# An LSTM step reordered: gates in two banks per half, the forget gate first, c by a scan, x's share from stacked bf16 parts

## The chip, the cores and the metric

The kernel runs on one core of one Trainium2 chip. Its time is the device time of one execution in microseconds, the median of several runs. The profile comes from one further execution. Its engines are TensorE (PE, its weight loads apart as PEld), VectorE (DVE), ScalarE (ACT), GpSimd (POOL) and SyncE (SP), which issues DMAs.

## The reference

Four residual stages work on x of shape 4 x 1024 x 512. The second and the fourth are LSTM layers and are what the change touches. The first masks x by a threshold; the third is a gated cumulative sum; both stay as they are.

```python
xW = einsum('ntd,dg->ntg', x, Wx) + b          # b: 4*512
def step(carry, xw_t):
    prev_h, prev_c = carry
    a = xw_t + prev_h @ Wh                     # 4 x 2048, gates i, f, o, g
    i, f, o = sigmoid of a[:, 0:512], a[:, 512:1024], a[:, 1024:1536]
    g = tanh(a[:, 1536:])
    next_c = f * prev_c + i * g
    next_h = o * tanh(next_c)
# 1024 steps; h0 is cond_1024, c0 is 0; x = x + hs
```

## The kernel before

The function lstm is called once for each layer; names of its tiles begin with p_ in the first and q_ in the second. It keeps weights and x on the core. A loop on each engine runs 128 rounds of U = 8 steps. Engines pass work on by semaphores alone, in the order that is written out for each.

h has 4 rows (the batch) of 512 units. The units are split in two halves, A (chunks 0 and 1 of 128 units) and B (chunks 2 and 3). H holds h times 2^12 as two fp16 parts in 8 columns, w16 holds Wh as two fp16 parts. TensorE keeps the 8 columns of H as stationary operand in one of four column tiles of 32 (j), so that four matmuls with the weights of four sets of units run side by side. h_product makes four such matmuls of 256 columns. Half A's four gates of 8 groups of 32 columns lie in the bank PA, half B's in PB.

In a step TensorE waits for h_a (half A's h), multiplies it into PA and partly into PB, waits for h_b, completes PA (gates_a), then PB (gates_b). After VectorE has emptied a bank, the seed puts x's share of the next step into it: three matmuls over the full array that pick 4 of 32 rows of the bf16 parts XP by the selection matrix SEL. Between the two seeds stands a piece of the x product for the next round (fp32, 4 matmuls of 256 columns).

VectorE turns a bank's columns into units on partitions by 32 x 32 transposes into GT, in three pieces (g; i and f; o), adds the two parts (both_parts), multiplies (i, f) with (g, c) in one instruction, adds for c, and makes h by three products. ScalarE makes tanh g, sigmoid i and f, sigmoid o and tanh c for each half. Once in 8 steps VectorE adds the bias to the x product (L586) and splits it into three bf16 parts with ScalarE (L530, L534, L434, L437). GpSimd adds the 8 finished h to x (L350), and VectorE waits for that before it overwrites HH.

Of the kernel before, what the change touches and what calls it, by code (L numbers as in the profile page):

```python
# [14 lines left out]
BF16 = mybir.dt.bfloat16  # L15
# [6 lines left out]
P = 128  # L22
NC = D // P
Q = 32
# [8 lines left out]
EARLY = 3  # L33
# [8 lines left out]
W_TOP = 2.0 ** 14  # L42
# [3 lines left out]
class Sems:  # L46
# [5 lines left out]
    def __getitem__(self, n):  # L52
        return self.h[n]

# [192 lines left out]
def lstm(nc, m, tag, x_all, weights, wh, b, wh_there, rounds=ROUNDS, also_load=()):  # L247
# [6 lines left out]

    with ExitStack() as ctx:
        s = Sems(nc, ctx, tag, "bias exponent usual xr high rest mid low parts seeded sel0 sel1 sel amaxk amax amaxall rcp sc hi lo xc xw zero next "
                               "gates_a trg_a trif_a tr_a preg_a pre_a preo_a if_a ig_a c_a tc_a hi_a h_a "
                               "gates_b trif_b tr_b pre_b preo_b if_b ig_b c_b tc_b hi_b h_b xadd "
                               + " ".join(f"wh{k}" for k in range(wh_there, NC)))
        sbt = lambda n, shape, dt=F32: ctx.enter_context(nc.sbuf_tensor(tag + n, shape, dt))  # L260
        pst = lambda n: ctx.enter_context(nc.psum_tensor(tag + n, [P, 512], F32))
        H = sbt("H", [P, 2, NC, 2 * B], F16)
        HH = sbt("HH", [P, U, NC * B])
        XC = sbt("XC", [P, NC, UB])
        XR = sbt("XR", [P, NG * Q])
        bias = sbt("bias", [P, NG * Q])
        XM = sbt("XM", [P, 2, NG * Q], BF16)
        XP = sbt("XP", [P, 3, NG * Q], BF16)
        SEL = sbt("SEL", [P, U, NJ, Q], BF16)
# [5 lines left out]
        outv, amax, amaxall, e2, rcp, sc, inv = (sbt(n, [P, 1]) for n in ("outv", "amax", "amaxall", "e2", "rcp", "sc", "inv"))  # L275
        PA, PB, PX = pst("PA"), pst("PB"), pst("PX")


        PREG, PRE, PREB, GC, TC = pst("PREG"), pst("PRE"), pst("PREB"), pst("GC"), pst("TC")
        wide = lambda a: a.rearrange("p g n -> p (g n)")  # L280

        class Group:


            def __init__(self, name, chunk, col, pre_g, pre_if):
                self.chunks = slice(chunk, chunk + NF)
                self.cols = slice(chunk * B, (chunk + NF) * B)
                m = NF * B
                self.pre_g, self.pre_if = pre_g[:, 0:m], pre_if[:, 0:2 * m]
                self.pre_o = sbt("PREO" + name, [P, m])  # L290
                self.g_and_c = GC[:, col:col + 2 * m]
                self.g, self.c = self.g_and_c[:, 0:m], self.g_and_c[:, m:]
                self.tanh_c = TC[:, col:col + m]
                self.ifo = sbt("IFO" + name, [P, 3 * m])
                self.i_f, self.o = self.ifo[:, 0:2 * m], self.ifo[:, 2 * m:]
                self.igfc = sbt("IGFC" + name, [P, 2 * m])

        first = Group("A", 0, 0, PREG, PRE)
        second = Group("B", NF, 4 * NF * B, PREB, PREB[:, NF * B:])
# [4 lines left out]
        by_unit = lambda a: a.rearrange("p (c b) -> p c b", b=B)  # L304

# [5 lines left out]
        @block.sync  # L311
        def _(sp):
            for k in range(wh_there, NC):
                load_weight(stage, wh, sp, s[f"wh{k}"], [k])
            with nc.allow_non_contiguous_dma(reason="the bias of a column tile's units, on each of its rows"):
                for j in range(NJ):
                    v = b.rearrange("(o g c j i) -> j o g c i", o=1, g=4, j=NJ, i=Q)[j]
                    rows = bias[Q * j:Q * (j + 1), :].rearrange("p (g c i) -> p g c i", c=NF, i=Q)
                    for at, gates, units in in_chip_order():
                        n = gates.stop - gates.start  # L320
                        for c in range(NF):
                            sp.dma_start(rows[:, at // NF:at // NF + n, c, :],
                                         v[:, gates, units.start + c, :].broadcast_to([Q, n, Q])).then_inc(s["bias"], 16)
            for dst, src in also_load:
                sp.dma_start(dst, src).then_inc(s["next"], 16)
            if also_load:
                sp.wait_ge(s["next"], 16 * len(also_load))

        @block.gpsimd
        def _(pool):  # L330
            nc.gpsimd.memset(HH[:], 0.0).then_inc(s["xadd"], 1)
            nc.gpsimd.tensor_copy(XC[:], xt[:, :, 0:UB]).then_inc(s["xc"], 1)  # L332
            nc.gpsimd.memset(SEL[:], 0.0).then_inc(s["sel0"], 1)
            pool.wait_ge(s["sel0"], 1)
            nc.gpsimd.affine_select(out=SEL[:, :, :, 0:B], in_=SEL[:, :, :, 0:B], compare_op=ALU.not_equal, fill=1.0, base=0,
                                    pattern=[[-B, U], [-Q, NJ], [-1, B]], channel_multiplier=1).then_inc(s["sel1"], 1)
            pool.wait_ge(s["amax"], 1)
            nc.gpsimd.partition_all_reduce(amaxall[:], amax[:], P, bass.bass_isa.ReduceOp.max).then_inc(s["amaxall"], 1)
            pool.wait_ge(s["xw"], 1)
            nc.gpsimd.tensor_copy(XC[:], xt[:, :, UB:2 * UB]).then_inc(s["xc"], 1)  # L340
            with pool.Fori(0, rounds) as r:
                pool.wait_ge(s["xw"], r + 2)
                for c in range(NC):
                    last = nc.gpsimd.tensor_copy(XC[:, c, :], x_all[:, bass.ds(r * UB + (c * XCOLS + 2 * UB), UB)])
                last.then_inc(s["xc"], 1)
                pool.wait_ge(s["h_a"], r * U + (U + 1))
                pool.wait_ge(s["h_b"], r * U + (U + 1))
                for c in range(NC):
                    here = xt[:, c, bass.ds(r * UB, UB)].rearrange("p (u b) -> p u b", b=B)
                    last = nc.gpsimd.tensor_tensor(here, here, HH[:].rearrange("p u (c b) -> p u c b", b=B)[:, :, c, :], ALU.add)  # L350
                last.then_inc(s["xadd"], 1)

        @block.tensor
        def _(pe):
            def x_product(n):
                k, half = divmod(n, 2)
                lo, hi = half * (NG // 2), (half + 1) * (NG // 2)
                for j in range(NJ):
                    last = nc.tensor.matmul(PX[Q * j:Q * j + UB, lo * Q:hi * Q], XC[:, k, :], tile_cols(wx_sb, k, j, lo, hi),  # L359
# [3 lines left out]
            def seed(u, bank, lo, hi):  # L363
                for i in range(3):
                    last = nc.tensor.matmul(bank[:, 0:(hi - lo) * Q], SEL[:, u].rearrange("p j m -> p (j m)"), XP[:, i, lo * Q:hi * Q],  # L365
                                            start=(i == 0), stop=False, skip_group_check=True)
                return last

            def h_product(u, k, part, bank, lo, hi):
                for j in range(NJ):  # L370
                    last = nc.tensor.matmul(bank[Q * j:Q * j + 2 * B, 0:(hi - lo) * Q], H[:, u % 2, k, :],  # L371
                                            w16[:, part, k, j, lo * Q:hi * Q], start=False,
                                            stop=(k == NC - 1 and part == 1), skip_group_check=True)
                return last

            pe.wait_ge(s["xc"], 1)
            for n in range(U):
                last = x_product(n)
            wh_arrived(pe)
            for k in range(NC):  # L380
                for j in range(NJ):
                    last = nc.tensor.matmul(PX[Q * j:Q * j + B, :], m.cond[:, k, :], tile_cols(stage, k, j, 0, NG),
                                            start=False, stop=True, skip_group_check=True)
            last.then_inc(s["xw"], 1)
            pe.wait_ge(s["lo"], NC * NJ)
            pe.wait_ge(s["hi"], NC)
            pe.wait_ge(s["sel"], 1)
            pe.wait_ge(s["parts"], 1)
            pe.wait_ge(s["low"], 1)
            seed(0, PA, 0, GA)  # L390
            seed(0, PB, GA, NG)
            pe.wait_ge(s["xc"], 2)
            for n in range(EARLY):
                x_product(n)
            first_half = [(k, part) for k in range(NF) for part in range(2)]
            second_half = [(k, part) for k in range(NF, NC) for part in range(2)]
            in_between = first_half[:2]
            with pe.Fori(0, rounds) as r:
                for u in range(U):
                    now = pe.snap(r * U + (u + 1))  # L400
# [6 lines left out]
                    for k, part in second_half:  # L407
# [472 lines left out]
```

## Time and profile before

| | us |
|---|---|
| median of 3 runs (8653.25 to 8656.25) | 8654.77 |
| span of the profiled execution | 8652.0 |
| first layer's loop (219.30 to 4163.30) | 3944.0 |
| second layer's loop (4679.20 to 8623.20) | 3944.0 |
| all the rest of the span | 764.0 |

The page gives busy time for each engine. Matmuls overlap one another, so a busy TensorE need not be at its limit. A row of a timeline says when an instruction starts, how long it takes, and in brackets how long its engine stood idle before and what ended that.

### The profile page before, as it was taken

The numbers are of one execution on the slowest core, as the hardware profiler recorded it, in microseconds if no ns is written. First come the engines' busy times: TensorE is split into PE (matmuls) and PEld (weight loads), VectorE is DVE, ScalarE is ACT, GpSimd is POOL, SyncE is SP. The second block draws the span as 40 slices with busy tenths as digits, with TensorE's granted clock in tenths as the row PEclk, the third lists the DMA queues.
The fourth block names the chain that finished last, engine by engine and source line by source line (L and its number), as shares of the span: only waits on it lengthen the run. The fifth ranks groups of instructions, "written<-read, shape, count | busy, mean of one in ns | idle before, by whom it ended". The sixth has DMA issues, their size and how long they took to land. (4 is left out here: it accounts for less than half of the span.)

```text
span 8652.0 us, 400132 instructions
## 1 busy us (share of the span) xinstructions
PE 7642.7 (88%) x161068; PEld 4218.0 (49%) x161068; DVE 6743.4 (78%) x44271; ACT 3536.3 (41%) x17511; POOL 569.1 (7%) x2117
## 2 busy tenths in 40 slices
PE   1899999999999999999984999999999999999998
PEld 1455555555555555555432555555555555555555
DVE  7777777777777777777677777777777777777777
ACT  4344444444444444444443444444444444444443
POOL 4000000000000000000011000000000000000000
PEclk5999999999999999999997999999999999999999
DMA  2000000000000000000001000000000000000001
GB/s 94 0 0 0 0 0 0 0 0 0 0 0 0 0 0 0 0 0 0 0 0 41 0 0 0 0 0 0 0 0 0 0 0 0 0 0 0 0 0 39
DMA packets 36420, 37.71 MB, mean 4 GB/s; under 512 B 10272, under 2 KB 26656, under 8 KB 36384
## 3 DMA queue, kind: packets, MB, share of 16 engines
q1 hardware_dynamic: 36384, 37.25, 1.3%
q8 instruction: 20, 0.33, 0.0%
q14 instruction: 16, 0.13, 0.0%
HBM read 28.85 MB, written 8.39 MB: 4 GB/s over the span
## 5 line engine op out<-in xcount | busy, mean ns | idle before, releaser
L371 PE MATMUL q_PA<-scratch,q_H 128*8 128x256 f16 x32768 | 1250.5, 273 | 39.2
L371 PE MATMUL p_PA<-scratch,p_H 128*8 128x256 f16 x32768 | 1251.2, 273 | 38.2
L371 PE MATMUL p_PB<-scratch,p_H 128*8 128x256 f16 x32768 | 1250.8, 273 | 0.0
L371 PE MATMUL q_PB<-scratch,q_H 128*8 128x256 f16 x32768 | 1250.2, 273 | 0.0
L555 DVE STREAM_TRANSPOSE p_GT<-p_PA 128x64 f32<-128x64 f32 (+1 forms) x3072 | 706.9, 255 | 506.3 <-PE p_PA L371 465.3
L555 DVE STREAM_TRANSPOSE q_GT<-q_PA 128x64 f32<-128x64 f32 (+1 forms) x3072 | 707.5, 255 | 504.9 <-PE q_PA L371 464.1
L371 PEld LDWEIGHTS p_PA<-scratch,p_H 128*8 128x8 f16 x32768 | 614.6, 85 | 587.2 <-DVE p_H L577 520.0
L371 PEld LDWEIGHTS q_PA<-scratch,q_H 128*8 128x8 f16 x32768 | 614.0, 85 | 588.1 <-DVE q_H L577 521.4
L371 PEld LDWEIGHTS p_PB<-scratch,p_H 128*8 128x8 f16 x32768 | 796.6, 87 | 98.7
L371 PEld LDWEIGHTS q_PB<-scratch,q_H 128*8 128x8 f16 x32768 | 796.0, 87 | 99.1
L365 PE MATMUL p_PA<-p_XP,p_SEL 128*128 128x256 bf16 x3075 | 512.5, 275 | 306.8 <-DVE p_GT L555 289.3
L365 PE MATMUL q_PA<-q_XP,q_SEL 128*128 128x256 bf16 x3075 | 512.4, 275 | 305.6 <-DVE q_GT L555 289.9
L359 PE MATMUL p_PX<-xb,p_XC 128*32 128x256 f32 x8280 | 663.2, 393 | 103.2 <-POOL p_XC L332 103.2
L359 PE MATMUL q_PX<-xa,q_XC 128*32 128x256 f32 x8280 | 661.5, 392 | 74.6 <-POOL q_XC L332 74.6
L555 DVE STREAM_TRANSPOSE q_GT<-q_PB 128x64 f32<-128x64 f32 (+1 forms) x3072 | 667.4, 253 | 6.1 <-POOL xb L350 6.1
L555 DVE STREAM_TRANSPOSE p_GT<-p_PB 128x64 f32<-128x64 f32 (+1 forms) x3072 | 666.2, 252 | 6.8 <-POOL xa L350 6.6
L469 ACT ACTIVATE p_GC<-p_PREG 128x8 f32<-128x8 f32 x1024 | 165.9, 162 | 1215.9 <-DVE p_PREG L558 1215.5
L469 ACT ACTIVATE q_GC<-q_PREG 128x8 f32<-128x8 f32 x1024 | 165.9, 162 | 1214.8 <-DVE q_PREG L558 1214.4
L365 PE MATMUL p_PB<-p_XP,p_SEL 128*128 128x256 bf16 x3075 | 514.7, 276 | 6.5 <-DVE p_GT L555 6.5
L365 PE MATMUL q_PB<-q_XP,q_SEL 128*128 128x256 bf16 x3075 | 514.7, 276 | 6.0 <-DVE q_GT L555 6.0
L365 PEld LDWEIGHTS p_PA<-p_XP,p_SEL 128*128 128x128 bf16 x3075 | 218.3, 97 | 612.7 <-DVE p_GT L555 502.2
L365 PEld LDWEIGHTS q_PA<-q_XP,q_SEL 128*128 128x128 bf16 x3075 | 218.2, 97 | 611.3 <-DVE q_GT L555 502.5
(181 smaller groups left out, 11583.5 us busy)
## 6 DMA issues: line engine op xcount, KB each, us to landing
scratch<-in_x_dram SPq DMA_DIRECT2D x8, 1024.0 KB, 5.3
out_dram<-xa SPq DMA_DIRECT2D x16, 512.0 KB, 5.9
xb<-in_L_cond_Wx_dram SPq DMA_DIRECT2D x8, 384.0 KB, 7.1
xb<-in_L_cond_Wh_dram SPq DMA_DIRECT2D x8, 384.0 KB, 7.2
xa<-in_L_cond_Wx_dram SPq DMA_DIRECT2D x8, 384.0 KB, 5.9
xa<-in_L_cond_Wh_dram SPq DMA_DIRECT2D x8, 384.0 KB, 5.9
xb<-in_L_cond_Wx_dram SPq DMA_DIRECT2D x8, 128.0 KB, 6.8
xb<-in_L_cond_Wh_dram SPq DMA_DIRECT2D x8, 128.0 KB, 7.1
```

What stands on the lines that cost most here:

```text
L359: last = nc.tensor.matmul(PX[Q * j:Q * j + UB, lo * Q:hi * Q], XC[:, k, :], tile_cols(wx_sb, k, j, lo, hi), start=(n == 0), stop=(n == U - ...
L365: last = nc.tensor.matmul(bank[:, 0:(hi - lo) * Q], SEL[:, u].rearrange("p j m -> p (j m)"), XP[:, i, lo * Q:hi * Q], start=(i == 0), stop ...
L371: last = nc.tensor.matmul(bank[Q * j:Q * j + 2 * B, 0:(hi - lo) * Q], H[:, u % 2, k, :], w16[:, part, k, j, lo * Q:hi * Q], start=False, s ...
L469: nc.scalar.activation(first.g, first.pre_g, ACT.Tanh, scale=scale)
L555: return nc.vector.transpose(wide(GT[:, lo:hi, :]), bank[:, (lo - start) * Q:(hi - start) * Q])
```

## The change

The weights, the x product and the order of units stay. What differs:

- Each half has two PSUM banks, bank_q for g and i and bank_f for f and o. g's weights and bias are doubled, so that one tanh with half the scale gives tanh g and tanh of i/2. sigmoid i is (tanh(i/2) + 1)/2, so the kernel keeps 2c. A scan over 32 columns (add, then multiply, 4 columns for each unit and row) makes 2c = (g)(tanh(i/2) + 1) + f (2c) from operands laid out with ones and zeros.
- TensorE's order is f of A, then g and i of A, f of B, then the rest, o last. 16 matmuls have 128 or 64 columns each instead of 256. tf_a and tf_b are waits for the transposes of f, since o is written into the same bank.
- The seed is one matmul for each column tile and bank over 99 stacked rows: three bf16 parts of x's share (32 rows each) and three of the bias. SyncE moves the parts there by 12 DMAs for each 8 steps, into one of two buffers.
- x's share is split on ScalarE out of PSUM (three copies), while TensorE takes each part off the bank by a product with a negative identity (take_off). VectorE's three passes go.
- HH, XC, XP and the x bank have two buffers. The loop's body holds two rounds (v = 0, 1), 16 steps, and runs 64 times.

```diff
-W_TOP = 2.0 ** 14
+W_TOP = 2.0 ** 13
...
+                for buf in range(2):
+                    for j in range(NJ):
+                        sp.dma_start(XP[PARTS * UB + part:PARTS * UB + part + 1, buf, j, :], XS[j:j + 1, part, :]).then_inc(s["biasp"], 16)
...
+            with sp.Fori(0, ROUNDS // 2) as r:
+                for v in range(2):
+                    sp.wait_ge(s["seeded"], now)
+                    for part, made in enumerate(("xhi", "xmid", "xlo")):
+                        sp.wait_ge(s[made], now)
+                        for j in range(NJ):
+                            sp.dma_start(XP[part * UB:(part + 1) * UB, 1 - v, j, :], XS[Q * j:Q * (j + 1), part, :]).then_inc(s["xp"], 16)
...
+            def take_off(buf, part):
+                for j in range(NJ):
+                    last = nc.tensor.matmul(PX[buf][Q * j:Q * (j + 1), :], NEG[:, Q * j:Q * (j + 1)], XS[:, part, :],
+                                            start=False, stop=True, skip_group_check=True)
+            def seed(u, buf, bank, cols):
+                for j in range(NJ):
+                    last = nc.tensor.matmul(bank[Q * j:Q * j + 2 * B, 0:(hi - lo) * Q], SEL[0:SEED_ROWS, u, :],
+                                            XP[0:SEED_ROWS, buf, j, lo * Q:hi * Q], start=True, stop=False, skip_group_check=True)
...
-                    pe.wait_ge(s["h_a"], now)
-                    for k, part in first_half:
-                        h_product(u, k, part, PA, 0, GA)
-                    for k, part in in_between:
-                        h_product(u, k, part, PB, GA, NG)
-                    pe.wait_ge(s["h_b"], now)
...
+                        pe.wait_ge(st["h_a"], now)
+                        h_product(u, first, first.bank_f, 0, first.fo)
+                        h_product(u, first, first.bank_q, 0, first.q)
+                        h_product(u, first, second.bank_f, 0, second.fo)
+                        pe.wait_ge(st["h_b"], now)
+                        h_product(u, second, first.bank_f, 0, first.f).then_inc(st["f_a"], 1)
+                        h_product(u, second, first.bank_q, 0, first.q).then_inc(st["q_a"], 1)
+                        h_product(u, second, second.bank_f, 0, second.f).then_inc(st["f_b"], 1)
+                        h_product(u, second, second.bank_q, 0, second.q)
+                        pe.wait_ge(st["tf_a"], now)
+                        h_product(u, second, first.bank_f, NF, first.o).then_inc(st["o_a"], 1)
+                        h_product(u, first, second.bank_q, 0, second.q).then_inc(st["q_b"], 1)
+                        pe.wait_ge(st["tf_b"], now)
+                        h_product(u, second, second.bank_f, NF, second.o).then_inc(st["o_b"], 1)
+                        last = x_product(buf, (u + AHEAD) % U)
...
+                        pe.wait_ge(st["tq_a"], now)
+                        seed(nxt, at, first.bank_q, first.q)
+                        pe.wait_ge(st["to_a"], now)
+                        seed(nxt, at, first.bank_f, first.fo)
...
+            def new_c(half):
+                return nc.vector.tensor_tensor_scan(half.scanned, half.first, half.second, 0.0, ALU.add, ALU.mult)
```

VectorE's new order in a step, with ScalarE's results that it waits for in brackets: transposes of f_a and q_a; sum for f of A; transpose of f_b; sum for g and i of A; transpose of o_a; forget (f times 2c) of A [sf_a]; sum for f of B; sum for o of A; new_c of A [sq_a]; transposes of q_b and o_b; sum for g and i of B; whole_h and high_h of A [so_a, t_a]; forget of B [sf_b]; sum for o of B; low_h of A; new_c of B [sq_b]; whole_h and high_h of B [so_b, t_b]; low_h of B. In u = 2 and 3 the take_off stands behind the x product on TensorE; the seeds of half B wait for tq_b and to_b. ScalarE does for each half sigmoid f, tanh of g and i, sigmoid o, tanh c, and in steps 2, 3 and 4 of a round first a copy of a part of x.

## Rows read from the trace of the kernel before

**Rows 1.** The profile's page, its span and the engines.
```profile
span 8652.0 us, 400132 instructions
...
PE 7642.7 (88%) x161068; PEld 4218.0 (49%) x161068; DVE 6743.4 (78%) x44271; ACT 3536.3 (41%) x17511; POOL 569.1 (7%) x2117
```

**Rows 2.** Busy time by stretch, the two layers' loops; the columns are named.
```profile
core 0: us, PE busy (x) PEld busy (x) DVE busy (x) ACT busy (x) POOL busy (x), PEclk, DMA share, GB/s
...
219.30:4163.30 3944.00, 3609.31 (x79880) 2007.07 (x79872) 3095.93 (x21888) 1599.42 (x8576) 196.72 (x1020) 1.00 0.00 0
...
4679.20:8623.20 3944.00, 3608.17 (x79880) 2005.70 (x79872) 3097.57 (x21888) 1600.94 (x8576) 196.89 (x1020) 1.00 0.00 0
```

**Rows 3.** Timeline of VectorE over one step, and ScalarE's last instruction: start, duration.
```profile
229.34 0.45 DVE L555 STREAM_TRANSPOSE p_GT<-p_PA 128x64 f32<-128x64 f32 x2 [0.72 <-PE p_PA L371]
229.72 0.15 DVE L558 TENSOR_TENSOR p_PREG<-p_GT 128x8 f32<-128x8 f32 x1
229.83 0.18 DVE L558 TENSOR_TENSOR p_PRE<-p_GT 128x16 f32<-128x16 f32 x1
...
230.36 0.24 DVE L555 STREAM_TRANSPOSE p_GT<-p_PB 128x64 f32<-128x64 f32 x1
230.53 0.15 DVE L566 TENSOR_TENSOR p_GC<-p_IGFCA 128x8 f32<-128x8 f32 x1
...
231.62 0.17 DVE L566 TENSOR_TENSOR p_GC<-p_IGFCB 128x8 f32<-128x8 f32 x1
...
231.83 0.16 ACT L482 ACTIVATE p_TC<-p_GC 128x8 f32<-128x8 f32 x1 [0.27 <-DVE p_GC L566]
...
232.03 0.16 DVE L570 TENSOR_TENSOR p_HH<-p_IFOB,p_TC 128x8 f32<-128x8 f32 x1 [0.23 <-ACT p_TC L482]
232.10 0.15 DVE L571 SCALAR_TENSOR_TENSOR p_H<-p_IFOB,p_TC 128x8 f16<-128x8 f32 x1
232.29 0.17 DVE L577 SCALAR_TENSOR_TENSOR p_H<-p_HH,p_H 128x8 f16<-128x8 f32 x1
233.18 0.25 DVE L555 STREAM_TRANSPOSE p_GT<-p_PA 128x64 f32<-128x64 f32 x1 [0.72 <-PE p_PA L371]
```

**Rows 4.** Timeline of TensorE over the end of the same step.
```profile
231.22 0.50 PE L365 MATMUL p_PB<-p_XP,p_SEL 128*128 128x256 bf16 x3
231.65 0.32 PEld L371 LDWEIGHTS p_PA<-scratch,p_H 128*8 128x8 f16 x16 [0.21 <-DVE p_H L577]
231.65 0.61 PE L371 MATMUL p_PA<-scratch,p_H 128*8 128x256 f16 x16
232.09 0.39 PE L371 MATMUL p_PB<-scratch,p_H 128*8 128x256 f16 x8
232.52 0.61 PE L371 MATMUL p_PA<-scratch,p_H 128*8 128x256 f16 x16
```

**Rows 5.** Groups by line: the scans of the third stage; loads of h.
```profile
L371 PEld LDWEIGHTS p_PB<-scratch,p_H 128*8 128x8 f16 x32768 | 796.6, 87 | 98.7
...
L763 DVE TENSOR_TENSOR_SCAN xb<-one,scratch 128x1024 f32<-128x1024 f32 x16 | 40.4, 2525 | 0.6
```

**Rows 6.** Issues of DMAs and a copy ahead of the loop; landing times by tile.
```profile
194.78 9.69 SPq L322 DMA_DIRECT2D p_bias<-in_L_cond_b_dram  x18
...
206.57 0.63 ACT L434 ACTIVATE p_XM<-p_XR 128x512 bf16<-128x512 f32 x1 [2.03 <-DVE p_XR L545]
...
scratch<-in_x_dram SPq DMA_DIRECT2D x8, 1024.0 KB, 5.3
...
p_bias<-in_L_cond_b_dram SPq DMA_DIRECT2D x16, 12.0 KB, 1.8
```

**Rows 7.** VectorE's transposes, what ended their waits: us in all, times.
```profile
  POOL xa L350: 6.6, 1
  POOL xb L350: 6.1, 1
```

**Rows 8.** Instruction packets: third stage, its loads; rounds 1; rounds 2 to 128.
```profile
q8 instruction: 6, 0.10, 0.1%
...
L696 PEld LDWEIGHTS g_z<-xa,scratch 128*128 128x128 f32 x768 | 150.4, 198 | 249.2 <-issue 246.4 <-DVE scratch L729 2.8
...
q8 instruction: 4, 0.07, 0.8%
...
q8 instruction: 1, 0.02, 0.0%
```

More of the change, by code:

```diff
@@ L53, in __getitem__ @@
         return self.h[n]
+STEP_SEMS = ("f_a q_a o_a f_b q_b o_b tf_a tq_a to_a tf_b tq_b to_b pf_a pq_a po_a pf_b pq_b po_b sf_a sq_a so_a sf_b sq_b so_b "
+             "fc_a fc_b c_a c_b t_a t_b hi_a hi_b h_a h_b")
 def in_chip_order():
@@ L244, in _, with lstm @@
                     mask(i - 3)
-def lstm(nc, m, tag, x_all, weights, wh, b, wh_there, rounds=ROUNDS, also_load=()):
+def lstm(nc, m, st, layer, x_all, weights, wh, b, wh_there, also_load=()):
+    tag, past = "pq"[layer] + "_", layer * T
     with ExitStack() as ctx:
-        s = Sems(nc, ctx, tag, "bias exponent usual xr high rest mid low parts seeded sel0 sel1 sel amaxk amax amaxall rcp sc hi lo xc xw zero next "
-                               "gates_a trg_a trif_a tr_a preg_a pre_a preo_a if_a ig_a c_a tc_a hi_a h_a "
-                               "gates_b trif_b tr_b pre_b preo_b if_b ig_b c_b tc_b hi_b h_b xadd "
+        s = Sems(nc, ctx, tag, "bias biasf biash biasm biasr biasl biasp exponent usual xw xhi xmid xlo sub xp xc dbl seeded "
+                               "sel0 sel1 sel neg0 neg amaxk amax amaxall rcp sc hi lo zero h0 next xadd "
                                + " ".join(f"wh{k}" for k in range(wh_there, NC)))
@@ L286, in __init__ @@
+        PX = [pst("PX0"), pst("PX1")]
+        PREQ, CS = pst("PREQ"), pst("CS")
+        class Half:
+            def __init__(self, name, chunk):
+                n = 0 if chunk == 0 else 1
+                self.ks = range(chunk, chunk + NF)
                 self.chunks = slice(chunk, chunk + NF)
                 self.cols = slice(chunk * B, (chunk + NF) * B)
-                m = NF * B
-                self.pre_g, self.pre_if = pre_g[:, 0:m], pre_if[:, 0:2 * m]
-                self.pre_o = sbt("PREO" + name, [P, m])
@@ L291, in __init__ @@
[L291 to L299, printed above, removed]
+                self.bank_q, self.bank_f = pst("Q" + name), pst("F" + name)
@@ new lines, in __init__ @@
+                at = n * GA
+                self.q, self.f, self.o = (at, at + 2 * NF), (at + 2 * NF, at + 3 * NF), (at + 3 * NF, at + 4 * NF)
+                self.fo = (at + 2 * NF, at + 4 * NF)
+                self.pre_q = PREQ[:, n * 2 * M:(n + 1) * 2 * M]
+                self.pre_f, self.pre_o = sbt("PREF" + name, [P, M]), sbt("PREO" + name, [P, M])
+                self.sig_f, self.sig_o = sbt("SIGF" + name, [P, M]), sbt("SIGO" + name, [P, M])
+                self.tanh_c = sbt("TC" + name, [P, M])
@@ L300, in lstm @@
+        first, second = Half("A", 0), Half("B", NF)
         wx_sb, stage, w16 = weights
@@ L314, in _ @@
                 load_weight(stage, wh, sp, s[f"wh{k}"], [k])
-            with nc.allow_non_contiguous_dma(reason="the bias of a column tile's units, on each of its rows"):
-                for j in range(NJ):
[L317 to L323, printed above, removed]
+            with nc.allow_non_contiguous_dma(reason="the bias in the order of the column tiles"):
+                v = b.rearrange("(g c j i) -> j g c i", g=4, j=NJ, i=Q)
+                for at, gates, units in in_chip_order():
+                    for g in range(gates.start, gates.stop):
+                        here = (at + (g - gates.start) * NF) * Q
+                        sp.dma_start(BF[:, here:here + NF * Q].rearrange("p (c i) -> p c i", c=NF),
+                                     v[:, g, units, :]).then_inc(s["bias"], 16)
@@ L335, in _ @@
[L335 to L336 removed]
+            nc.gpsimd.memset(NEG[:], 0.0).then_inc(s["neg0"], 1)
+            for part in range(PARTS):
+                pool.wait_ge(s["sel0"], part + 1)
+                nc.gpsimd.affine_select(out=SEL[:, :, 0:B], in_=SEL[:, :, 0:B], compare_op=ALU.not_equal, fill=1.0, base=-part * UB,
+                                        pattern=[[-B, U], [-1, B]], channel_multiplier=1).then_inc(s["sel0"], 1)
@@ L340, in _ @@
[L340 to L351, printed above, removed]
+            with pool.Fori(0, ROUNDS // 2) as r:
+                for v in range(2):
+                    made = pool.snap(r * 2 + (v + 1))
+                    pool.wait_ge(s["xw"], made)
+                    for c in range(NC):
+                        last = nc.gpsimd.tensor_copy(XC[:, v, c, :], x_all[:, bass.ds(r * (2 * UB) + (c * XCOLS + (v + 2) * UB), UB)])
+                    last.then_inc(s["xc"], 1)
+                    ready = pool.snap(r * (2 * U) + (past + v * U + U + 1))
+                    pool.wait_ge(st["h_a"], ready)
+                    pool.wait_ge(st["h_b"], ready)
+                    for c in range(NC):
+                        here = xt[:, c, bass.ds(r * (2 * UB) + v * UB, UB)].rearrange("p (u b) -> p u b", b=B)
+                        last = nc.gpsimd.tensor_tensor(here, here, HH[:, v].rearrange("p u (c b) -> p u c b", b=B)[:, :, c, :], ALU.add)
+                    last.then_inc(s["xadd"], 1)
@@ new lines, in h_product @@
+            def h_product(u, half, bank, at, cols):
+                lo, hi = cols
+                for k in half.ks:
+                    for part in range(2):
+                        for j in range(NJ):
+                            last = nc.tensor.matmul(bank[Q * j:Q * j + 2 * B, at * Q:(at + hi - lo) * Q], H[:, u % 2, k, :],
+                                                    w16[:, part, k, j, lo * Q:hi * Q], start=False,
+                                                    stop=(k == NC - 1 and part == 1), skip_group_check=True)
@@ L383, in _ @@
                                             start=False, stop=True, skip_group_check=True)
             last.then_inc(s["xw"], 1)
+            pe.wait_ge(s["neg"], 1)
+            pe.wait_ge(s["xhi"], 1)
+            take_off(0, 0).then_inc(s["sub"], 1)
+            pe.wait_ge(s["xmid"], 1)
+            take_off(0, 1).then_inc(s["sub"], 1)
+            pe.wait_ge(s["xc"], 2)
+            for n in range(AHEAD):
+                x_product(1, n)
+            pe.wait_ge(s["zero"], 8)
             pe.wait_ge(s["lo"], NC * NJ)
@@ L551, in _ @@
-            nc.vector.memset(H[:, 0, 0:NF], 0.0).then_inc(s["h_a"], 1)
-            nc.vector.memset(H[:, 0, NF:], 0.0).then_inc(s["h_b"], 1)
-            def transposed(bank, start, lo, hi):
-                return nc.vector.transpose(wide(GT[:, lo:hi, :]), bank[:, (lo - start) * Q:(hi - start) * Q])
-            def both_parts(dst, lo, hi):
-                return nc.vector.tensor_tensor(dst, GT[:, lo:hi, 0:B], GT[:, lo:hi, B:2 * B], ALU.add)
-            def multiply(group, x, now):
-                dve.wait_ge(s["if_" + x], now)
-                nc.vector.tensor_tensor(group.igfc[:], group.i_f, group.g_and_c, ALU.mult).then_inc(s["ig_" + x], 1)
@@ L620, in _, with transposed @@
-            dve.wait_ge(s["xadd"], rounds + 1)
+            dve.wait_ge(s["zero"], 14)
+            nc.vector.memset(H[:], 0.0).then_inc(s["h0"], 1)
+            if layer == 0:
+                dve.wait_ge(s["h0"], 1)
+                nc.vector.memset(H[:, 0, 0:NF], 0.0).then_inc(st["h_a"], 1)
+                nc.vector.memset(H[:, 0, NF:], 0.0).then_inc(st["h_b"], 1)
+            def transposed(bank, at, cols):
+                lo, hi = cols
+                return nc.vector.transpose(GT[:, lo:hi, :].rearrange("p g n -> p (g n)"), bank[:, at * Q:(at + hi - lo) * Q])
```

405 lines of the change are left out of this document (229 added, 176 removed).

## Prediction

> **What bounds the kernel.** I read the page first. TensorE is marked busy for 88% of the span and VectorE for 78%, and no DMA matters [rows 1]. Busy shares decide nothing here, so I took the stages next: the two LSTM layers take 3944.0 us each, 7888 of 8652, with the clock fully granted [rows 2]. That is 3.85 us for each of 1024 steps of a layer, and everything else together is 764 us. The question is therefore what one step waits for. The timeline of one step answers it. The first transposes of two neighbouring steps start at 229.34 and 233.18, a period of 3.84 us [rows 3]. VectorE stands idle twice in it: 0.72 us before those transposes, waiting for TensorE, and 0.23 us before the last product, waiting for ScalarE's tanh. In between it is never free. TensorE's 16 products that end the first wait start at 232.52, 0.06 us after the second half's h is written (232.29 + 0.17), and the transposes follow 0.66 us later [rows 3, 4]. So the step is a ring: h of the second half, TensorE's head, VectorE's queue, tanh, h. TensorE is not the bound: its half that depends on h_a starts at 231.65, when the seeds are out of its way, and it has room.
>
> **Durations that I read off.** VectorE starts its next instruction before the last has ended. A 64-column transpose delays the next one by 0.17 (230.36 to 230.53), the 64 and the 128 together by 0.38 (229.34 to 229.72), so the 128 by 0.21. A sum or product takes 0.15 to 0.18 and delays the next by 0.07 (232.03 to 232.10) to 0.11 (229.72 to 229.83); I take 0.09 for sums of transposed data and 0.07 to 0.08 for the rest. A dependent instruction starts 0.03 after the end of the one it waits for (231.62 + 0.17 to ScalarE's 231.83) [rows 3, 4]. In column tiles a group of four matmuls of 256 columns takes 0.11: 16 of them start in 0.44, from 231.65 to 232.09 [rows 4]. From the last start to VectorE it is 0.66 - 3 x 0.11 = 0.33, of which 0.107 are 256 columns at 2.4 GHz, so 0.22 is fixed.
>
> **The step after the change.** I put zero where h_b is complete.
> - Head. TensorE wakes after 0.05. Only the f columns of k = 2, 3 come first: four groups of 64 columns. No row has 64 or 128 columns. From below they cost columns plus the 0.002 that a group of 256 shows above its columns, 0.029 and 0.056. From above each costs a load's 0.087 [rows 5] plus 0.002, if a load had to end before its matmul. The records are nearer to the first: matmuls start within 0.01 of their loads, and 16 loads of 0.087 fit into 0.32 [rows 4]. I take 0.029 and 0.056. f_a is at VectorE at 0.05 + 3 x 0.029 + 0.22 + 0.03 = 0.40 (0.72 before), q_a at 0.17 + 3 x 0.056 + 0.22 + 0.053 = 0.62.
> - Queue. From 0.62 VectorE goes without a gap: 128-transpose 0.21, pre_f 0.09, transpose f_b 0.17, pre_q 0.09, transpose o_a 0.17, forget 0.08, pre_f of b 0.09, pre_o 0.09, scan 0.13, transposes of b 0.21 and 0.17, pre_q 0.09, two products for h_a 0.14, forget 0.08, pre_o 0.09, low h_a 0.08. These are 1.98, up to 2.60. ScalarE keeps pace: tanh of c_a ends near 2.06 and is wanted at 2.21. TensorE delivers q_b near 1.3, wanted at 1.74.
> - Tail. Scan of b 0.21 + 0.03, tanh 0.18 + 0.03, whole h 0.07, high h 0.16 + 0.03, low h 0.17: 0.88. The period is 0.62 + 1.98 + 0.88 = 3.48 us.
> - The scan replaces a product and a sum. Nothing so small was scanned before; 1024 columns take 2525 ns, 2.5 ns a column [rows 5]. For 32 columns: not under 0.16, the short instruction alone, nor, with 32 x 2.5 and an unknown start on top of a short one's 0.17, over 0.30 [rows 3, 5]. I take 0.21, a short instruction's 0.15 and most of the columns. It stands in the period twice, so the ends are 3.38 and 3.66.
> - Off the ring: six seeds over the full array (0.109 each) become 16 matmuls in column tiles, four groups of 0.056. The seeds also no longer force the 0.09 of a change between full array and tiles: a seed pair ends near 231.56, and tiles start at 231.65 [rows 4]. TensorE reaches the wait for h_a near 2.25, h_a comes at 2.68, and its 12 groups (0.67) end before h_b at 3.48. In steps 2 and 3 the take_off adds 4 x 512 columns in tiles, 0.22, inside the same 0.43. The three VectorE passes over x of 0.69 per 8 steps go away; they cost next to nothing before, since a step of all 1024 takes 3.85 on average and one without such a pass 3.84 [rows 2, 3]. ScalarE gets three copies of 0.63 per 8 steps [rows 6]. It is busy 1599 us of 3944 [rows 2], and from t_b's end at 3.04 to the next sigmoid of f at 3.48 + 1.02 it has 1.46 us; without that cover 3 x 0.63 per 8 steps would cost 0.24 a step.
> - SyncE now issues 12 DMAs per 8 steps. 18 issues took 9.69 us [rows 6], so 6.5 us of 27.8; they have about three steps to land and such DMAs take 1.8. Hidden.
>
> Loops: 2048 x 3.48 = 7127, against 7888: -761.
>
> **Ahead of the loops.** ScalarE may not overwrite XS until 24 bias DMAs have gone, 24 x 0.54 + 1.8 = 14.8 us from the bias parts on. Half of the weights and the last x part (three more DMAs deep) come behind. Before, the bias was in place by the time the first x was ready. That makes about 14 us per layer; below, 6 if the DMAs run beside the doubling of weights, above 20. Taken: +28. On the other side VectorE's first wait for GpSimd's addition, 6.64 and 6.1 us, goes because HH has two buffers [rows 7]: -13.
>
> **The loop body.** This is the cost that the diff does not show. TensorE's program comes in packets of 16 KB. In the stage between the layers, 6 packets bring 0.10 MB for 768 pairs of load and matmul and little else, so an instruction is about 64 bytes [rows 8]. A body before is 8 x 156 instructions, 80 KB. Its packets come in the first round, 4 of them, and in the following 3900 us a single one: it stays on the core [rows 8]. The new body holds 16 steps of some 368 instructions: 5900, or 377 KB, 23 packets. It is certain that it is 4.7 times larger, open is whether it stays. A packet occupies an engine for about 1 us (4 packets, 0.8% of 16 engines over 32 us) [rows 8]. If the body doesn't stay, at each of 128 turns of the loops TensorE waits for its first packet. From below that is nothing (0.43 us of cover at the end of the step, or fetching ahead). From above I have the 5.3 us that 1 MB needed to land; nearest in size are the small DMAs with 1.8 [rows 6]. I take 1 + 1.2 for the way there - 0.5 of cover = 1.7 us, 128 x 1.7 = +218.
> [...]
>
> **Sum.** 8652 - 761 + 28 - 13 + 218 = 8124 in the profiled execution's terms (779 in the rivals is 764 + 28 - 13). The median of the runs is 8654.77, 3 above its span: 8127, rounded 8130.
>
> **Rivals.**
> - A, the forecast: body fetched anew, stall only at the turn, 0.7 to 2.7 us each: 8000 to 8260. Chance 0.42.
> - B, nothing is paid for the body: 7910. For it speaks that packets once in the loop cost no visible wait in round one. Chance 0.14.
> - C, steps nearer to 3.7: packets are also late inside a round, or the scan costs 0.30, or separate wait instructions slow VectorE. 23 packets in 55.7 us leave 2.4 us for each, and TensorE goes through its 256 instructions in bursts. At 3.6 to 3.7 per step plus the turns: 8370 to 8580. Chance 0.22.
> - D, slower: packets arrive one after another and set the pace. One place, TensorE's sequencer; it decides from 2.67 us a packet (23 x 2.67 = 61.4 us = 16 steps of 3.84). At 3 us, between a small DMA's 1.8 and the 5.3 of 1 MB [rows 6], a step is 4.31 and the kernel 2048 x 4.31 + 779 = 9610. Against it: 1 us of transfer. Chance 0.12.
> - E, slower: small matmuls don't pack. At 0.089 each, 40 groups for h and 4 seeds with x's 0.43 are 4.35 us of TensorE per step: 2048 x 4.35 + 779 = 9690. The bound passes 3.84 where a group costs 0.078 on average (44 x 0.078 + 0.43). Against it speak the loads that overlap [rows 4]. Chance 0.07.
> [...]
> - F, no change beyond 0.2% (17 us), by a mixture of the losses: 0.03.
>
> **How the numbers follow.** 0.2% is about what a measurement of this kernel can tell from none. Faster are A, B and C, 0.78, less 0.01 for a tail of C beyond the old time: 0.77. Slower are D, E and that tail, 0.20; same is F, 0.03. The range starts under B, with a scan of 0.16: 7850. Above it takes in A, C and the near part of D and E, until no more than 2 in 10 is outside: 8950. The likeliest case alone is 8000 to 8260.
>
> **What would show it.** In the profile after: steps 3.48 us apart inside a round; VectorE's wait for f_a 0.4 instead of 0.72; groups of 64 columns 0.03 apart; a scan of some 0.21; instruction packets on the TensorE queue in the thousands (23 x 128 = 2944) or still about 20; a gap ahead of the first h products of each 16th step. Few packets mean B. Steps of 4 us with TensorE never idle mean E, gaps with VectorE waiting for it mean D. The prediction fails if the body's price is misjudged or if VectorE's queue needs longer per instruction than the old spacing.

## Result and the profile after

The changed kernel takes 12,369.11 us (median of 4 runs, 12,354.23 to 12,374.77) against 8,655.3 us of the kernel before beside it: a ratio of 1.4288, 95% interval 1.4268 to 1.4309. It is 43% slower; 8,130 was forecast. The page after, to be read against [rows 1, 2, 8]:

```profile
span 12361.6 us, 851092 instructions
...
PE 7677.5 (62%) x380288; PEld 5824.3 (47%) x380288; DVE 6370.1 (52%) x45597; ACT 3704.2 (30%) x17511; POOL 555.0 (4%) x2129
...
q8 instruction: 3207, 52.54, 1.8%
q14 instruction: 654, 5.36, 0.1%
...
L649 DVE STREAM_TRANSPOSE p_GT<-p_FA 128x64 f32<-128x64 f32 x2048 | 506.9, 248 | 1897.0 <-PE p_FA L425 1894.9
```

Every engine's busy share is lower than before, so none of them is the bound by its work. VectorE waits 1,895 us for TensorE's f columns in one layer alone, and TensorE is idle as well. Two queues that carry instructions stand out. One brought 3,207 packets of 16 KB; before, the whole program brought some 20. 128 turns of the two loops by 25 packets are 3,200, so all of TensorE's loop body is brought again at each turn. The timeline of TensorE after (start, duration, instruction, in brackets the idle time before it) shows what that does:

```profile
2006.53 0.23 PE L416 MATMUL p_QA<-p_XP,p_SEL 99*8 99x128 bf16 x4
2006.59 0.22 PE L416 MATMUL p_FA<-p_XP,p_SEL 99*8 99x128 bf16 x2
2008.13 0.22 PE L416 MATMUL p_FA<-p_XP,p_SEL 99*8 99x128 bf16 x2 [1.32 <-issue]
...
2008.27 0.42 PE L425 MATMUL p_FA<-scratch,p_H 128*8 128x128 f16 x16
2008.49 0.42 PE L425 MATMUL p_QA<-scratch,p_H 128*8 128x128 f16 x16
2008.71 0.42 PE L425 MATMUL p_FB<-scratch,p_H 128*8 128x128 f16 x16
...
2009.62 0.23 PE L425 MATMUL p_FA<-scratch,p_H 128*8 128x64 f16 x6
2011.97 0.26 PE L425 MATMUL p_FA<-scratch,p_H 128*8 128x64 f16 x10 [2.12 <-issue]
```

The gaps fall inside a group of matmuls on the same tile, where no semaphore is waited for: "issue" means that nothing in the profile releases the engine. The sixth of the 16 matmuls for o_a is out at 2009.62, the seventh comes at 2011.97. The DMA view for the stretch from 2000 to 2061 us gives the rate:

```profile
q8 instruction: 17, 0.28, 2.0%
```

17 packets in 61 us are one in 3.6 us. (Their starts in the trace, 803 of them between 1,000 and 3,900 us, are 3.61 us apart on average, with a tenth of the intervals under 3.35.) 25 x 3.61 = 90.3 us for 16 steps are 5.64 us a step; VectorE's steps of the first layer stand 5.635 us apart on average. That is the loss in one product. But a sum that fits is not yet a cause; a program with twice the matmuls has other ways to be slow.

### The profile page after: what moved, and what is told of

Read it like the earlier page. It is cut to its first block and busy times, and to the rows that moved or that the text cites. A ratio compares the mean times of both kernels' runs of the same rounds, so it can differ in the third digit from the quotient of the medians.

```text
span 12361.6 us, 851092 instructions
## 1 busy us (share of the span) xinstructions
PE 7677.5 (62%) x380288; PEld 5824.3 (47%) x380288; DVE 6370.1 (52%) x45597; ACT 3704.2 (30%) x17511; POOL 555.0 (4%) x2129
## 3 DMA queue, kind: packets, MB, share of 16 engines
q8 instruction: 3207, 52.54, 1.8%
## 5 line engine op out<-in xcount | busy, mean ns | idle before, releaser
L425 PE MATMUL p_FA<-scratch,p_H 128*8 128x128 f16 (+1 forms) x49152 | 1239.1, 214 | 1026.2 <-issue 872.8
L425 PE MATMUL q_FA<-scratch,q_H 128*8 128x128 f16 (+1 forms) x49152 | 1256.6, 214 | 803.5 <-issue 634.2
L425 PE MATMUL q_FB<-scratch,q_H 128*8 128x128 f16 (+1 forms) x49152 | 1228.1, 214 | 497.4 <-issue 497.2
L425 PE MATMUL p_FB<-scratch,p_H 128*8 128x128 f16 (+1 forms) x49152 | 1208.5, 214 | 319.5 <-issue 319.0
L425 PE MATMUL p_QB<-scratch,p_H 128*8 128x128 f16 x32768 | 912.7, 232 | 463.5 <-issue 463.5
L425 PE MATMUL q_QB<-scratch,q_H 128*8 128x128 f16 x32768 | 932.0, 233 | 392.6 <-issue 392.6
L425 PEld LDWEIGHTS q_FB<-scratch,q_H 128*8 128x8 f16 x49152 | 853.2, 93 | 594.0 <-issue 536.6
L425 PE MATMUL q_QA<-scratch,q_H 128*8 128x128 f16 x32768 | 1006.3, 238 | 145.5 <-issue 142.8
L425 PE MATMUL p_QA<-scratch,p_H 128*8 128x128 f16 x32768 | 993.2, 239 | 142.8 <-issue 142.0
L425 PEld LDWEIGHTS p_FB<-scratch,p_H 128*8 128x8 f16 x49152 | 834.4, 93 | 280.9 <-issue 232.0
```

The lines of the kernel that those rows point to most:

```text
L425: last = nc.tensor.matmul(bank[Q * j:Q * j + 2 * B, at * Q:(at + hi - lo) * Q], H[:, u % 2, k, :], w16[:, part, k, j, lo * Q:hi * Q], star ...
```

## Experiments

Theory D: a loop body that TensorE cannot hold is fetched again each turn, and the packets set the pace. Theory E: the many small matmuls cost it, wherever their program lies. In the later forecasts D1 says that VectorE's body is too large for VectorE as well, D2 that the turn has another cause, and D3 that what counts is how many blocks a body touches, with the one beyond its end. All times are medians of 4 runs or more, beside runs of the kernel before (8,656.5, 8,657.2, 8,645.3 and 8,656.7 us, for four sets of experiments); "packets" are those of TensorE's instruction queue over the whole program.

**Same work, larger body.** TensorE's loop of the kernel before, written out over 2 and 4 rounds:

```
-            with pe.Fori(0, rounds) as r:
-                for u in range(U):
+            with pe.Fori(0, rounds // 2) as rr:      # // 4
+                for v in range(2):                   # range(4)
+                    r = rr * 2 + v                   # rr * 4 + v
+                    for u in range(U):
```

> The kernel before, with TensorE's loop body written out for 16 steps instead of 8 (same instructions executed, same order, 64 turns a layer instead of 128). Theory D (the loop body is larger than what TensorE's sequencer holds, so every 16 KB of it is fetched again each turn, one packet ahead, 3.6 us apart, plus about 4 us when the loop turns): about 10 packets a turn, some 1,280 in all instead of 20; 10 x 3.6 = 36 us are hidden under the 61 us that 16 steps take, so only the turns cost: 128 x 3 to 4 us, 9,030 to 9,170 us. Theory E (the many small matmuls are what costs, not the size of the body): 8,655, unchanged, whatever is fetched.

> The same with 32 steps in TensorE's body, 32 turns a layer. Theory D: about 20 packets a turn, again 1,280 in all, half as many turns: 64 x 3 to 4 us, 8,850 to 8,910 us. Theory E: 8,655. If the loss is the same as in the body of 16 steps, it hangs on packets and not on turns.

Measured: 9,291.8 us (ratio 1.0730, 1.0712 to 1.0748), 1,515 packets; 8,945.9 us (1.0333, 1.0315 to 1.0350), 1,370 packets. Both execute the matmuls of the kernel before in the same order, so E expected 8,655. Steps inside a turn stay at 3.84 us: the packets come while the engine works. The loss is at the turn, (9,291.8 - 8,656.5) / 128 = 4.96 us and 289.4 / 64 = 4.52 us, more than the 3 to 4 I gave it. With half the turns the loss is nearly halved, with about as many packets.

**More and smaller matmuls.** In the kernel before, a product of 256 columns as two of 128, for bank PB, and for both:

```
             def h_product(u, k, part, bank, lo, hi):
-                for j in range(NJ):
+                n = (hi - lo) // 2 if lo else hi - lo      # both banks: (hi - lo) // 2
+                for at in range(0, hi - lo, n):
+                    for j in range(NJ):
```

> The kernel before, each product of bank PB as two matmuls of 128 columns instead of one of 256; body of 8 steps kept (about 1,800 to 1,900 instructions of 64 bytes, 7.5 packets of 16 KB). 32 matmuls more a step of 128 columns. [...] Theory E (a matmul of 128 columns costs 0.08 to 0.09 us and does not pack with its neighbours): 9,600 or more.

> The kernel before, the products of both banks as two matmuls of 128 columns; 64 matmuls more a step than before, body of about 9.3 packets. Theory D: all are refetched each turn; 9.3 x 3.6 = 33 us plus 3 to 4 us at the turn against the 30.8 us that 8 steps take: 36 to 37 us, 256 rounds, about 10,000 us (9,500 to 10,300), some 2,400 packets. Theory E: twice the loss of the run with one bank split.

Measured: 10,076.7 us (1.1640, 1.1621 to 1.1659) and 10,864.2 us (1.2550, 1.2529 to 1.2571). The first is what E foretold (9,600 or more). By D it has to mean that a body of 111 KB doesn't stay where 80 KB did. The profile's page has 2,310 packets, 9.0 a turn, for a body of 1,774 instructions, 111 KB, 6.9 packets. The second lies above D's range (9,500 to 10,300) and short of E's: twice the first's loss of 1,420 us would be 11,500. Its 2,695 packets fall unevenly, 10.0 a turn in the first layer's loop and 11.0 in the second's, with the same instructions in both. A round of 8 steps takes 37.6 us with 10 packets and 41.3 us with 11, which is 3.6 us for the packet. That is not all that counts: in the first run, with 9.0 packets in both layers, the rounds take 35.2 and 37.5 us, and why is open. The packets of the second run start 3.60 us apart (median, 1,000 to 3,900 us) with no other DMA in the loop, so the new DMAs of x's parts are not what spaces them.

The first run still left two readings, so I placed its loop with not one instruction of it changed:

```
-            with pe.Fori(0, rounds) as r:
+            with nc.Fori(0, rounds, engines=OrderedEngineSet([pe.engine]), head_slot={pe.engine: 0}) as r:
```

> The kernel with one bank's products split (10,077 us, 9.0 packets a turn though its body is 1,774 instructions, 111 KB, 6.9 packets), the same instructions, but TensorE's loop placed so that its first instruction begins a block of 256. It then lies across 7 blocks instead of 8. Theory D3 (what counts is the number of blocks that the body touches, plus the one beyond its end that is fetched ahead; eight are held): 7 + 1 = 8 stay, packets fall from 2,310 to some 20, 8,655 to 8,700 us. If less than eight are held, or if the matmuls themselves cost (theory E): 10,077, unchanged.

Measured: 8,643.8 us (0.9998, 0.9989 to 1.0008), 10 runs. The page's row of the kernel as it lay, then of the one that was placed:

```profile
q8 instruction: 2310, 37.85, 1.5%
```

```profile
q8 instruction: 25, 0.41, 0.0%
```

10,076.7 - 8,643.8 = 1,433 us hang on this placement (some 1,420 by the two ratios). The same run speaks against E: 32 more matmuls of 128 columns a step cost nothing. It also fits D3's count: 1,774 instructions that begin a block touch seven blocks of 16 KB, and with them 25 packets came in the whole program; as the loop lay before, 9.0 came each turn, which is eight blocks touched and the one beyond. How the loop lay then is inferred from those 9.0 packets, and that eight blocks are the limit is D3's reading of these two runs.

**The changed kernel with its matmuls kept and its code made small.** TensorE's body holds two steps; the parts that differ by place (x product, take_off, seeds) stand behind three branches:

```
             with pe.Fori(0, ROUNDS // 2) as r:
-                for v in range(2):
-                    for u in range(U):
-                        now = pe.snap(r * (2 * U) + (past + v * U + u + 1))
+                with pe.Fori(0, U) as i:
+                    for u in range(2):
+                        now = pe.snap(r * (2 * U) + i * 2 + (past + u + 1))
...
+                        one_of(i, 0, U, lambda n: tail(r, n // NF // 2, n % 4 * 2 + u, now), tag + "_end", tag)
```

> The changed kernel with TensorE's loop body written as two steps; what differs between the 16 places of a double round (the x product, the take-offs, the seeds of the next step) stands in 8 variants for each of the two, and three branches choose one. The matmuls executed and their order on TensorE are the same, the code is about 1,420 instructions, 91 KB, instead of about 6,200. Theory D: packets only when it is first loaded (some tens), and steps of 3.48 us plus 0 to 0.5 us for the branches: 8,130 to 9,100 us, most likely 8,400. Theory E: the matmuls are the same, so 11,000 us or more.

Measured: 8,563.2 us (0.9896, 0.9880 to 0.9913), 23 packets, all 380,288 matmuls executed. That is 3,806 us less than the changed kernel, which had lost 3,714, so it is 1% faster than before. E, which expected 11,000 or more, is refuted. Its VectorE timeline over a turn:

```profile
1985.73 0.17 DVE L679 TENSOR_TENSOR p_HH<-p_SIGOB,p_TCB 128x8 f32<-128x8 f32 x1 [0.31 <-ACT p_TCB L580]
...
1986.01 0.17 DVE L687 SCALAR_TENSOR_TENSOR p_H<-p_HH,p_H 128x8 f16<-128x8 f32 x1
1986.58 0.25 DVE L666 STREAM_TRANSPOSE p_GT<-p_FA 128x64 f32<-128x64 f32 x1 [0.41 <-PE p_FA L426]
1986.80 0.32 DVE L666 STREAM_TRANSPOSE p_GT<-p_QA 128x128 f32<-128x128 f32 x1
...
1988.72 0.23 DVE L676 TENSOR_TENSOR_SCAN p_CS<-p_OPSB 128x32 f32<-128x32 f32 x1
1989.26 0.17 DVE L679 TENSOR_TENSOR p_HH<-p_SIGOB,p_TCB 128x8 f32<-128x8 f32 x1 [0.31 <-ACT p_TCB L580]
...
1989.54 0.17 DVE L687 SCALAR_TENSOR_TENSOR p_H<-p_HH,p_H 128x8 f16<-128x8 f32 x1
1992.79 0.25 DVE L666 STREAM_TRANSPOSE p_GT<-p_FA 128x64 f32<-128x64 f32 x1 [3.08 <-issue]
```

From the first row to the sixth is one step of 3.53 us (1985.73 to 1989.26). The last row is new: at the turn VectorE itself waits 3.08 us for nothing the profile shows, and the other instruction queue still has 654 packets, 8 KB each. VectorE's body of 16 steps (437 instructions) may have the same trouble in small.

**VectorE's body.** Four kernels. In one only VectorE's loop of the kernel before is written out over 16 steps, like TensorE's above:

> The kernel before with VectorE's body alone written out for 16 steps (about 510 instructions), TensorE's left at 8. Theory D1: VectorE's packets appear (some hundreds instead of 16) and each turn costs 2.4 to 3 us: 128 turns, 8,960 to 9,040 us. Theory D2: 8,656, unchanged.

Measured: 9,074.2 us (1.0496, 1.0480 to 1.0512), packets of the other queue 16 to 649, TensorE's still 20. So that queue is VectorE's, and a turn costs (9,074.2 - 8,645.3) / 128 = 3.35 us, more than the 2.4 to 3 expected. Two ways to take the stall out of the two-step kernel, a hint for the branch and a body of two steps:

```
-            with dve.Fori(0, ROUNDS // 2) as r:
+            with nc.Fori(0, ROUNDS // 2, engines=OrderedEngineSet([dve.engine]), hint_back_edge=True) as r:
```
```
                 for v in range(2):
-                    for u in range(U):
+                    with dve.Fori(0, U // 2) as i:
+                        for u in range(2):
...
+                at = i * (2 * NC * B) + ((v * U + u) * NC * B + half.cols.start)
+                return HH[:].rearrange("p v u n -> p (v u n)")[:, bass.ds(at, M)]
```

> [...]
```profile
2001.55 0.17 DVE L683 TENSOR_TENSOR p_HH<-p_SIGOB,p_TCB 128x8 f32 x1 [0.52 <-ACT p_TCB L580]
```

The wait is 0.52 where the two-step kernel has 0.31. VectorE's steps are 3.77 us apart on average, turns included, against 3.62 with the hint, and 0.15 x 2048 = 307 us are about the 293 between the two kernels. How much of these 0.15 is the register operation and how much the short loop's branches was not separated; together they take back most of what the turns give, and 48 us are left of it. The hint's packets fell too, which I hadn't foreseen (I had 654 staying), and its time is below the 8,250 to 8,563 of D1. The runs don't show by what the hint removes the packets. Placement had done it for TensorE (2,310 to 25), so it was tried alone:

```
-            with dve.Fori(0, ROUNDS // 2) as r:
+            with nc.Fori(0, ROUNDS // 2, engines=OrderedEngineSet([dve.engine]), head_slot={dve.engine: 0}) as r:
```

> The run with two steps on TensorE and the hint on VectorE took 8,222 us and its VectorE packets fell from 654 to 23. [...] This kernel has no hint, and VectorE's loop placed at the start of a block (two steps on TensorE as before). VectorE's packets are 8 KB, its body is 437 instructions, 3.4 packets. [...] If placement was what helped: 20 to 30 packets and 8,200 to 8,240.

Measured: 8,605.5 us (0.9945, 0.9922 to 0.9968), 657 packets, 5 a turn for a body of 3.4. Placement alone doesn't help here; the time is even 42 us above the two-step kernel's, which stays open. It took the hint, 8,222 us and 23 packets. Whether the hint moves the loop as well, the traces don't show.

**The pace.** Four kernels, each the changed one with one edit: a_high_only leaves out the products with the low part of Wh, a_seed_twice makes each seed two matmuls of 64 columns, a_hint gives TensorE's loop the hint shown above for VectorE's, and a16_dve_hint gives it to VectorE's loop alone. The first two edits:

```
-                    for part in range(2):
+                    for part in range(1):
```
```
-                for j in range(NJ):
+                n = (hi - lo) // 2
+                for at in (lo, lo + n):
+                    for j in range(NJ):
...
+                                                XP[0:SEED_ROWS, buf, j, at * Q:(at + n) * Q], start=True, stop=False, skip_group_check=True)
```

> The changed kernel without the products with the low part of Wh (left out, so the output lacks them): 80 matmuls less a step, the body about 14 packets instead of 25. Theory D: 14 x 3.6 = 51 us of packets against some 53 us of work of 16 steps, about 4 us at a turn: 3.5 to 3.9 us a step, 8,200 to 9,000 us. Theory E (every matmul costs alike, 80 of 186 gone from steps of 5.65 us): 3.2 us a step or less, 7,600.

> The changed kernel with each seed as two matmuls of 64 columns instead of one of 128: 16 matmuls more a step, the same columns, late in the step. Theory D: 512 instructions more in the body, 2.1 packets of 3.6 us a turn, 128 turns: +980 us, 13,350 (13,100 to 13,600). Theory E (time goes by columns and ends of groups): four groups of 0.03 us more a step, +60 to +250 us.

> The changed kernel with a prefetch hint for TensorE's branch at the end of its loop, given at the start of each turn; nothing else changed. Theory D: the packets stay (about 3,200) and still set the pace; only the longer step at the turn (9.5 us against 5.6) can get shorter: 0 to 4 us x 128, 11,850 to 12,370 us. If the time falls below 11,500, the stall is in the branch and not in the pace of packets.

> The changed kernel as it is (TensorE's body of 16 steps), with only VectorE's hint. Theory: TensorE's packets set the pace of every step and of the turn, and VectorE's stall of 2.4 to 2.9 us at the turn lies under TensorE's own: 12,250 to 12,369 us. If both stalls add up at the turn: 12,369 - 128 x 2.9 = 12,000 us.

Measured: 8,431.4 us (0.9740, 0.9724 to 0.9756), 1,927 packets; 13,431.9 us (1.5510, 1.5484 to 1.5536), 3,464 packets; 12,250.5 us (1.4144, 1.4121 to 1.4168), 3,083 packets; 12,358.4 us (1.4272, 1.4248 to 1.4295), 3,207. With the low products out, 16 steps are 16 x 3.39 = 54.2 us of work (53 was my estimate), so 15 packets a turn are 3.6 us of work each. Steps inside a turn are 3.39 us, undisturbed; 1,927 packets cost only at the turns, where a step takes 8.5 us, 5.1 more (4 expected, as in the changed kernel, where it is 9.8 against 5.64). E's 3.2 us a step was not reached.

In the second, both matmuls of a seed start their tile's sum anew and the kernel doesn't compute the reference; only its time is used. Late matmuls in a place with room cost 1,063 us, of which 257 more packets x 3.61 are 928. The rest goes with a slightly slower pace (3.65 us in the same stretch).

With TensorE's hint a turn has 24 packets instead of 25, and only 119 us are saved. The step at the turn falls from 9.8 to 7.8 us, but the packets are 3.72 us apart; 24 x 3.61 a turn would have given 11,870. So 3.61 is an average that moves by a few per cent between kernels, and why it moved here stays open. What took the packet away, the runs don't show.

The last says that VectorE's stall lies under TensorE's: with and without it the spreads of the runs overlap.

## Why the prediction was wrong

**The step that failed is "The loop body".** It counted nearly right: 23 packets a turn (25 came), about 1 us of transfer each (1.1: 1.8% of 16 engines over 12,362 us, by 3,207), thousands in all. It then charged them to one place, the turn, at 1.7 us, and let the other 22 come for nothing. Those 1.7 us, the +218 of the sum, were an estimate from the landing times of other transfers; no row of the kernel before shows a body that is fetched again. The runs show two prices. A turn costs 4.5 to 5.0 us on TensorE in the two kernels with a longer body, and 1,420 / 256 = 5.5 us in the one with a bank split. And packets follow one another in 3.61 us on average where the engine waits for them, while TensorE goes through one in 55.7 / 25 = 2.2 us of a forecast turn; 1.1 us is the transfer, what fills the rest stays open. So a body was safe from the pace here where its packets lasted longer than that (their starts are 5.8 us apart in the body of 16 steps of the kernel before, and 16 x 3.39 / 15 = 3.6 us of work with the low products left out), and they set the time where not (2.8 us of work a packet in the second layer with both banks split, 2.2 here). From the kernel with two steps to the changed one this is 12,369 - 8,563 = 3,806 us.

**Rival D had the mechanism** and its point of decision, 2.67 us a packet, with a chance of 0.12. Its price of 3 us was between two data transfers and no measurement of a program's fetch. With 25 x 3.61 it would have read 2048 x 5.64 + 779 = 12,330, against 12,369 measured. What I held against it, "1 us of transfer", was the share of time in which an engine is busy with a packet, and says nothing of how long until the next one is asked for. C's line that 2.4 us are left for each packet was the place to stop.

**VectorE's body** has no term in the prediction. It costs 8,563 - 8,222 = 341 us once TensorE's is out of the way (328 by the two ratios), and nothing that shows while it isn't.

**The step itself** was sized well, and shows in the kernels that fit. Head: h_b is written at 1986.18, f_a's transpose starts at 1986.58, q_a's at 1986.80: 0.40 and 0.62, as forecast (the terms given there add up to 0.39 and 0.61). Queue: 1986.80 to the scan of b at 1988.72, 1.92 for 1.98. Tail: 1988.72 to 1989.71, 0.99 for 0.88, since the scan takes 0.23 (0.21 forecast) and the wait behind it is 0.31. Period 3.53 for 3.48. Groups of four matmuls stand (2008.49 - 2008.27) / 4 = 0.055 us apart at 128 columns (0.056 forecast), so E is refuted for column tiles. Over both loops the medians are 0.029 us at 64 columns and 0.056 at 128 (kernel with two steps) and 0.109 at 256 (kernel before). 128 columns more take 0.053 us, 2.4 columns in a nanosecond, which bears out the forecast's 0.107 us for 256 columns and its 2.4 GHz.

**The sum without the body's price** was 7,910. The best version has 8,222, and 8,207 in its profiled execution: 0.05 x 2048 = 102 us are the longer step. Its mean step is 3.62, and the 0.09 above 3.53, some 185 us, goes with the branches that this version adds and its own turn (a step of 4.07 to 4.14 us); the two were not separated. The rest of the span is 792 us for 779 forecast, and 783 in the changed kernel.

## What to carry to other kernels

Count the instructions of each engine's loop body before unrolling, a matmul with its weight load as two (256 instructions to a packet of 16 KB here), and count the blocks that it touches, with one beyond (9.0 packets a turn came for a body of 6.9). Where the packets of a run show that the body doesn't stay, look at the time that TensorE needs for one block against the 3.6 us measured here. A change that splits operations finer is then better written as a short loop with branches (12,369 us to 8,563 here), as long as no address behind a wait comes from a register (0.21 us more of waiting here). A hint on the back edge is worth a try: it gave 341 us on VectorE, whose body had 437 instructions, and 119 on TensorE, whose 24 packets a turn are more than three times the seven blocks that stayed. In a profile the sign is a queue of instruction packets in the thousands, and waits on "issue" in the middle of a group on one tile (2.12 us here).

## What the hardware showed beyond that

- Moving a loop's start, with nothing else changed, took 10,077 us to 8,644. The same instructions fetched in 11 packets instead of 10 took 3.6 us more a turn.
- The granted clock was lower where gaps are: 1.00 in the loops before [rows 2], 0.89 to 0.90 in those of the changed kernel. In the stretch from 1998.0 to 2004.7 it is 0.50 (TensorE had stood idle for 2.05 us up to 1997.11), and products of 128 columns take twice the time:

```profile
2003.19 0.64 PE L425 MATMUL p_FA<-scratch,p_H 128*8 128x128 f16 x16
2003.62 0.64 PE L425 MATMUL p_QA<-scratch,p_H 128*8 128x128 f16 x16
```

  16 matmuls in 0.43 us where 2008.27 to 2008.49, at a granted 1.00, has 0.22. Every clock record of these runs is 0.50 or 1.00. What the lower one costs by itself was not measured; with the low products left out the granted clock is 0.91 over the span, and steps inside a turn stay at 3.39 us.
- A hint on VectorE's branch took its packets away altogether (654 to 23); on TensorE's, one packet of 25 a turn went.
- A register address behind a wait lengthened VectorE's idle time by 0.21 us (0.31 to 0.52): the register operation stands behind the wait, at 2001.34 after 2001.27, and the product 0.21 behind it. That kernel's mean step is 0.15 us longer than with the hint.
